# Two attention layers of a graph network: the weights of the messages read from PSUM, and turned back one place later

## The chip, the cores and the metric

The kernel runs on one core of one Trainium2 chip. The metric is the time of one execution on the device in microseconds (us). A core has five instruction streams that run beside each other and meet at semaphores: PE (matrix multiply, with its weight loads shown apart as PEld), DVE (vector), ACT (scalar), POOL and SP. Each stream takes its instructions in the order in which they are written: an instruction that waits holds up all that stand behind it on the same engine.

## The reference, cut to what matters

Four graph layers run one after the other on 3125 nodes of 256 features and 103125 edges, each with a residual. Layers 0, 1 and 3 are attention over edges, layer 2 sums messages by relation. The first two, with `s` and `t` the two ends of an edge, are

```
# layer 0: 16 heads, grouped by source
qe = q[s] * SCALE + edge_attr_18 @ Wq_rpe + bq_rpe
ke = k[t] + edge_attr_18 @ Wk_rpe + bk_rpe
compat = einsum('ehd,ehd->eh', qe, ke)
attn = segment_softmax(compat, s)          # exp(compat - max of the segment) / sum
out = segment_sum(v[t] * attn, s)

# layer 1: 8 heads, grouped by destination
scores = einsum('ehd,ehd->eh', q[dst], k[src] + ep) * scale * edge_weight
attn = segment_softmax(scores, dst)
out = segment_sum(attn * v[src], dst)      # then a projection and a feed-forward part
```

The kernel needs for each edge and head the exponential of its score less a maximum, and multiplies the edge's value row by it before the rows are summed.

## The kernel before

The edges are sorted once by source and once by destination into records of fixed places. `edge_layer` then serves layers 0, 1 and 3 (`kind` 0, 1, 3). One **step** handles 1024 edge places, 8 columns of 128 (G = 8); there are 107 steps in a layer. The steps are written out twelve to a round: round 0 stands alone, rounds 1 to 7 are a hardware loop (six jumps back), and the last 11 steps stand alone again.

A step *s* is spread over several bodies of the written order. In body *s* the engines work on steps *s* ("here"), *s*−1 (`older`), *s*−2 (`oldest`), and prepare *s*+1 (`ahead`) and *s*+2 (`beyond`). What matters for the change, with the line numbers of the profile:

- **PE `front`** (L1164, L1182, L1184) turns a row of segment numbers into PSUM, and in layer 0 two blocks of edge attributes too. ACT's `front` reads them back into `pen` (L1359) and `attr_t` (L1363), and counts `front_copied`.
- **PE `expand`** (L1209, L1212) brings the query rows to the edges, two columns at a time; DVE multiplies them with the gathered keys (`key_half` L1544 or L1549, `multiply_half` L1559) and reduces to scores (`finish_scores`).
- **PE `turn_scores`** (L1226) transposes the scores of `older` into bank 4. DVE's `scan` reads them there, finds the running maxima (L1494 to L1505), and ACT's `exponentials` takes the exponential.
- **PE `turn_back`** (L1239, L1240) transposes the exponentials and the maxima of `older` back into bank 0. ACT's `tails` (L1387) copies both behind the value rows in SBUF, and counts `tail_copied`. ACT goes on with `one_hot` (L1370, L1377), `move_sums` (L1399, L1401, L1405), a DMA of edge rows, and the next body's `part` (L1342) and `front`.
- **DVE `weigh`** (L1526) multiplies the value rows of `oldest` by the exponentials, in two halves, and counts `msg_done`. PE's `sums` (L1252) sums the weighted rows, one half after each `weigh`. In layer 1 `with_past` (L1263) adds the earlier rows of `acc`.

POOL gathers the key and value rows (L1142), SP brings the records. The order of each engine's work is that of its `body` function; nothing else schedules it. PSUM has 8 banks. Before the change the segment numbers are turned into bank 4 in layer 0, bank 0 in layer 1 and bank 5 in layer 3 (`SEG_BANK`); the attributes of layer 0 and what `turn_back` writes lie in bank 0.

Of the kernel before, what the change touches and what calls it, by code (L numbers as in the profile page):

```python
# [12 lines left out]
P = 128  # L13
N, DIM, E = 3125, 256, 103125
# [961 lines left out]
def edge_layer(nc, C, L, label, tab, q, acc, weights):  # L976


    kind, H, O, koff = L.kind, L.heads, L.order, L.koff
    MW, OW, ps = L.msg_width, L.out_width, C.psum  # L980
# [3 lines left out]
    HG = G * H  # L984
# [3 lines left out]
    HOT = F32 if kind < 3 else BF16  # L988
    BANKS = (1, 2, 5)
    LO_BANKS = (3, 3) if kind < 3 else (3, 2)  # L990
    SEG_BANK = {0: 4, 1: 0, 3: 5}[kind]
    UNROLL = 12
    ENDS = 96
    ROUNDS = -(-STEPS // UNROLL)
# [2 lines left out]
    def at(j, b):  # L997

        return lambda k, o: j * (UNROLL * k) + (b * k + o)
# [5 lines left out]
    def first_steps(j, b, n):  # L1005

        return isinstance(j, int) and j * UNROLL + b < n
# [7 lines left out]
    def after(j, b, lead):  # L1015

        if b + lead < size(j):
            return j, b + lead
        return None if isinstance(j, int) and j == ROUNDS - 1 else (j + 1, b + lead - UNROLL)
# [24 lines left out]
    with phase(nc, label) as ph:  # L1044
        rec = ph.sbuf("rec", [P, BUFS, G, RW])
        reci = rec[:].bitcast(I32)
        kv = ph.sbuf("kv", [P, BUFS, G, koff + OW])
# [17 lines left out]
        if kind == 0:  # L1065
            K = G // 2 * O.width
            w_attr = ph.sbuf("w_attr", [K, G // 2, 2 * QW])
            attr_t = ph.sbuf("attr_t", [K, 2, 2, P])
# [15 lines left out]
        front_copied = ph.sem("front_copied")  # L1084
# [25 lines left out]
        with ph.block() as block:  # L1110
# [37 lines left out]
            def _(pe):  # L1148
# [5 lines left out]
                def spread_lo(j, b, h):  # L1154

                    n = at(j, b)
                    if h == 0:
                        pe.wait_ge(cols_ready, n(1, 1))
                    if kind < 3:
                        pe.wait_ge(lo_apart, n(2, h))  # L1160
                    elif not first_steps(j, b, 1):
                        pe.wait_ge(lo_apart, n(2, h) - 1)
                    for c in range(4):
                        last = pe.matmul(ps[:, LO_BANKS[h], P * c:P * c + P], lo_b[:, 4 * h + c:4 * h + c + 1].to_broadcast([P, P]),  # L1164
                                         C.ident_b[:], start=True, stop=True)
                    last.then_inc(lo_rows, 1)

                def front(j, b):

                    n = at(j, b)  # L1170
                    spread_lo(j, b, 0)
                    if kind == 3:
                        spread_lo(j, b, 1)
                    pe.wait_ge(front_copied, n(1, 0))
                    if not first_steps(j, b, 3):
                        if kind == 0:
                            pe.wait_ge(below_done, n(1, 1) - 3)
                        if kind < 3:
                            pe.wait_ge(tail_copied, n(1, 1) - 3)
                    if kind == 0:  # L1180
                        for u in range(2):
                            pe.transpose(ps[0:K, 0, P * u:P * u + P],  # L1182
                                         rec[:, b % BUFS, 4 * u:4 * u + 4, :].rearrange("p c w -> p (c w)"), C.ident[:])
                    pe.matmul(ps[0:HG, SEG_BANK, 0:P], seg_wide[:].rearrange("p g h -> p (g h)"), C.to_next[:],  # L1184
                              start=True, stop=True).then_inc(front_turned, 1)
# [30 lines left out]
                def turn_scores(j, b):  # L1216

                    n = at(j, b)
                    pe.wait_ge(score_done, n(1, 1))
                    ahead = after(j, b, 2)  # L1220
                    if ahead and kind == 0:
                        pe.wait_ge(front_copied, at(*ahead)(1, 1))
                    if not first_steps(j, b, 1):
                        pe.wait_ge(below_done, n(1, 0))
                    pe.sem_inc(turns_begun, 1)
                    pe.transpose(ps[0:HG, 4, P:2 * P], score[:].rearrange("p g h -> p (g h)"), C.ident[:]).then_inc(score_turned, 1)  # L1226

                def turn_back(j, b):

                    n = at(j, b)  # L1230
                    pe.wait_ge(exp_done, n(1, 1))
                    pe.wait_ge(max_kept, n(1, 1))
                    ahead = after(j, b, 2)
                    if ahead and kind == 1:
                        pe.wait_ge(front_copied, at(*ahead)(1, 1))
                    if not first_steps(j, b, 1):
                        pe.wait_ge(tail_copied, n(1, 0))
                    pe.sem_inc(turns_begun, 1)
                    pe.transpose(ps[:, 0, 2 * P:2 * P + HG], expo[:], C.ident[0:HG, 0:HG])  # L1239
                    pe.transpose(ps[:, 0, 2 * P + HG:2 * P + 2 * HG], last_max[:], C.ident[0:HG, 0:HG]).then_inc(exp_turned, 1)  # L1240
# [31 lines left out]
                def body(j, b):  # L1272
                    inside = b < size(j)
                    older, oldest = lagging(j, b, 1), lagging(j, b, 2)
                    ahead, beyond = (after(j, b, 1), after(j, b, 2)) if inside else (None, None)
                    if inside:
                        expand(j, b, (2,))
                    if older:
                        turn_scores(*older)
                    if oldest:  # L1280
                        sums(*oldest, 0)
                        if kind == 1:
                            with_past(*oldest, 0)
                    if inside:
                        expand(j, b, (3,))
                    if oldest and kind == 1:
                        with_past(*oldest, 1)
                    if ahead:
                        spread_lo(*ahead, 1)
                    if older:  # L1290
                        turn_back(*older)
                    if ahead:
                        expand(*ahead, (0,))
                    if oldest:
                        sums(*oldest, 1)
                        if kind == 1:
                            with_past(*oldest, 2)
                    if ahead:
                        expand(*ahead, (1,))
                    if beyond:  # L1300
                        front(*beyond)
                    if oldest and kind == 1:
                        with_past(*oldest, 3)

                def body_by_heads(j, b):
                    inside = b < size(j)
                    older, oldest = lagging(j, b, 1), lagging(j, b, 2)
                    ahead, beyond = (after(j, b, 1), after(j, b, 2)) if inside else (None, None)
                    if older:
                        turn_scores(*older)  # L1310
                    if oldest:
                        sums(*oldest, 0)
                    if ahead:
                        expand(*ahead, None)
                    if beyond:
                        front(*beyond)
                    if older:
                        if oldest:
                            pe.wait_ge(msg_done, at(*oldest)(2, 2))
                        turn_back(*older)  # L1320
                    if oldest:
                        sums(*oldest, 1)
# [7 lines left out]
            def _(act):  # L1330
# [23 lines left out]
                def front(j, b):  # L1354
                    n = at(j, b)
                    act.wait_ge(front_turned, n(1, 1))
                    if not first_steps(j, b, 3):
                        act.wait_ge(max_kept, n(1, 0) - 2)
                    last = act.mul(pen[:, b % 3, 1:P], ps[0:HG, SEG_BANK, 1:P], BIG)  # L1359
                    if kind == 0:  # L1360
                        if not first_steps(j, b, 2):
                            act.wait_ge(at_edges, n(DU, 0) - DU)
                        last = act.copy(attr_t[:, b % 2], ps[0:K, 0, 0:2 * P].rearrange("k (h e) -> k h e", h=2))  # L1363
                    last.then_inc(front_copied, 1)

                def one_hot(j, b, between=None):
# [88 lines left out]
            def _(dve):  # L1455
# [61 lines left out]
                def weigh(j, b, h):  # L1517

                    if h == 0:
                        dve.wait_ge(tail_copied, at(j, b)(1, 1))  # L1520
                    t, r = slice(4 * h, 4 * h + 4), b % BUFS
                    v4 = kv[:, r, t, koff:koff + DIM].rearrange("p c (h d) -> p c h d", h=H)
                    exps = kv[:, r, t, koff + DIM:koff + MW]
                    if kind == 3:
                        exps = ps[:, 0, 2 * P:2 * P + HG].rearrange("p (c h) -> p c h", h=H)[:, t]
                    dve.tensor_tensor(v4, v4, bc(exps, dh), ALU.mult).then_inc(msg_done, 1)  # L1526

                def bank_of(b, m):
# [1649 lines left out]
```

## Time and profile before

| what | value |
|---|---|
| time, median of 3 runs | 8281.97 us (8277.6 to 8290.69) |
| time of the profiled execution | 8279.17 us |
| its span in the trace | 8277.3 us |
| PE busy over the span | 6112.7 us (74%) |
| DVE busy | 5202.5 us (63%) |
| ACT busy | 3760.2 us (45%) |
| POOL busy | 5207.5 us (63%) |

Shares over the whole span mix stages with different limits. The edge steps of layer 0 run from about 2390 to 3690 us of the span, those of layer 1 from about 3950 to 5310 us. What a change there is worth has to be read inside a step of these stretches: which instruction waits, and which ends last.

### The profile page before, as it was taken

How to read it: one execution, taken by the hardware profiler on the slowest of the kernel's cores; microseconds unless marked ns; L12 is line 12 of the kernel's file. 1: busy time of each engine (PE TensorE's matmuls, PEld its weight loads, DVE VectorE, ACT ScalarE, POOL GpSimd, SP SyncE). 2: the span in 40 equal slices, each digit the busy share in tenths (PEclk: the TensorE clock that was granted, in tenths of full speed). 3: DMA queues.
4: the chain of work that ended last, by engine and by line, in shares of the span. 5: the costliest groups of instructions: out<-in, count | busy, mean ns of one | idle time of the engine just before them, and what ended most of it. 6: DMA issues, size and time to landing. Idle time of an engine off the chain costs nothing. (4 is left out here: it accounts for less than half of the span.)

```text
span 8277.3 us, 147320 instructions
## 1 busy us (share of the span) xinstructions
PE 6112.7 (74%) x33956; PEld 4603.1 (56%) x33957; DVE 5202.5 (63%) x15296; ACT 3760.2 (45%) x11230; POOL 5207.5 (63%) x5160
## 2 busy tenths in 40 slices
PE   7766665666659999987898989799655555677675
PEld 7665554555546666654666666567333444455444
DVE  6787786666647777776888888721222223555556
ACT  3322222333336666662677777534000002777772
POOL 1577776777767777760766666410577774777772
PEclk9878777787779999998999999999777777888887
DMA  7511111111135555551666666511444443444442
GB/s 220 148 17 17 17 17 27 34 33 34 35 86 141 139 139 136 138 119 62 186 185 182 176 182 182 143 55 56 108 108 108 108 108 74 108 108 110 109 108 45
DMA packets 1026058, 850.07 MB, mean 103 GB/s; under 512 B 753591, under 2 KB 843109, under 8 KB 1025387
## 3 DMA queue, kind: packets, MB, share of 16 engines
q0 software_dynamic: 258592, 652.19, 28.8%
q1 hardware_dynamic: 721143, 147.68, 9.4%
q10 hardware_dynamic: 45780, 44.08, 1.6%
q8 instruction: 204, 3.34, 0.2%
q14 instruction: 339, 2.78, 0.1%
HBM read 722.89 MB, written 120.67 MB: 102 GB/s over the span
## 5 line engine op out<-in xcount | busy, mean ns | idle before, releaser
L1142 POOL DMA_INDIRECT edges_kv<-kv,edges_rec x1712 | 1878.5, 1097 | 793.1 <-issue 525.0
L1252 PE MATMUL banks<-edges_kv,edges_hot 128*128 128x288 f32 (+2 forms) x5136 | 1500.6, 441 | 335.2 <-DVE edges_kv L1526 282.6
L1252 PEld LDWEIGHTS banks<-edges_kv,edges_hot 128*128 128x128 f32 x5136 | 1027.2, 209 | 653.3 <-issue 335.3
L554 POOL DMA_INDIRECT by_src_records<-sort_by_src_rec,sort_pos_i x808 | 781.1, 967 | 478.1 <-DVE sort_pos_i L621 249.1
L1683 POOL DMA_INDIRECT edges_rows<-rel,edges_rec x856 | 810.6, 947 | 380.4 <-issue 256.9
L1142 POOL DMA_INDIRECT edges_kv<-feat,edges_rec x856 | 833.1, 973 | 271.8 <-issue 253.8
L1699 PE MATMUL banks<-edges_rows,edges_hot 128*128 128x256 f32 x1712 | 628.7, 531 | 463.6 <-DMA edges_rows<-rel,edges_rec 442.7
L554 POOL DMA_INDIRECT by_dst_records<-sort_by_dst_rec,sort_pos_i x808 | 780.8, 966 | 267.2 <-issue 232.9
L1699 PEld LDWEIGHTS banks<-edges_rows,edges_hot 128*128 128x128 f32 x1712 | 430.3, 263 | 662.1 <-issue 384.0
L1370 ACT ACTIVATE edges_off<-columns,edges_column 128x128 bf16<-128x128 f32 x2568 | 784.6, 390 | 0.0
L695 PE MATMUL banks<-sort_table,sort_hot_hi_t 128*128 128x128 f32 x3232 | 729.1, 363 | 54.2 <-DVE sort_junk L639 54.2
L690 PE MATMUL banks<-sort_hot_lo,sort_hot_hi 128*128 128x128 bf16 x1616 | 273.7, 261 | 599.4 <-ACT sort_table L594 599.1
L639 DVE SCALAR_TENSOR_TENSOR sort_junk<-banks,sort_hot_lo 128x128 bf16<-128x128 f32 x1616 | 435.0, 288 | 418.0 <-PE banks L695 409.1
L1515 DVE TENSOR_TENSOR acc<-edges_pair_sums,acc 128x288 f32 (+1 forms) x856 | 378.4, 442 | 480.2 <-DMA edges_kv<-feat,edges_rec 283.1
L1731 DVE TENSOR_TENSOR agg<-banks,agg 128x256 f32 x428 | 181.8, 425 | 767.4 <-PE banks L1699 767.3
L695 PEld LDWEIGHTS banks<-sort_table,sort_hot_hi_t 128*128 128x128 f32 x3232 | 590.5, 256 | 66.5 <-DVE sort_junk L639 64.9
L1342 ACT ACTIVATE edges_apart<-banks,minus_p 128x512 bf16<-128x512 f32 x642 | 429.3, 686 | 374.5 <-PE banks L1164 139.4
L631 DVE SCALAR_TENSOR_TENSOR sort_junk<-banks,sort_key_cur,sort_earlier 128x128 bf16<-128x128 f32 x1616 | 577.2, 414 | 5.8 <-PE banks L674 5.8
L1526 DVE TENSOR_TENSOR edges_kv<-edges_kv 128x1024 f32<-128x1024 f32 x428 | 520.4, 1216 | 3.5 <-ACT edges_kv L1387 3.5
L1212 PE MATMUL banks<-x,edges_hot_t 128*128 x1712 | 470.8, 398 | 54.5 <-issue 24.2
L2987 ACT ACTIVATE tables_square<-agg 128x1280 f32<-128x1280 f32 x5 | 6.4, 1271 | 1110.8 <-DVE agg L3051 1109.9
L690 PEld LDWEIGHTS banks<-sort_hot_lo,sort_hot_hi 128*128 128x128 bf16 x1616 | 142.0, 116 | 660.2 <-ACT sort_table L594 633.6
(436 smaller groups left out, 13402.0 us busy)
## 6 DMA issues: line engine op xcount, KB each, us to landing
edges_kv<-kv,edges_rec POOLq DMA_INDIRECT x1712
sort_feat<-in_edge_attr_dram SPq DMA_DIRECT2D x100, 256.0 KB, 3.3
rel<-tables_stage SPq DMA_DIRECT2D x100, 252.0 KB
by_dst_records<-by_dst_blank ACTq DMA_DIRECT2D x1, 17120.0 KB, 56.8
edges_rec<-by_dst_records SPq DMA_DIRECT2D x107, 160.0 KB
edges_rows<-rel,edges_rec POOLq DMA_INDIRECT x856
edges_kv<-feat,edges_rec POOLq DMA_INDIRECT x856
by_src_records<-sort_by_src_rec,sort_pos_i POOLq DMA_INDIRECT x808
```

The lines of the kernel that those rows point to most:

```text
L554: pool.indirect_dma_start(O.rec, bass.IndirectOffsetOnAxis(ap=pos_i[:, b, c:c + 1], axis=0), rec[:, b, c, :], None).then_inc(scattered[b], 16)
L631: last = dve.scalar_tensor_tensor(out=junk[:, 0, c, 0:P + mates].rearrange("p (t e) -> p t e", e=P), in0=ps[:, 4 + h, end - P - mates:end] ...
L639: dve.scalar_tensor_tensor(out=junk[:, 1, c, 0:P], in0=ps[:, 2 + c % 2, 0:P], scalar=1.0, in1=hot_lo[:, u, c, :], op0=ALU.mult, op1=ALU.mu ...
L695: pe.matmul(ps[:, 2 + c % 2, 0:P], hot_hi_t[:, u, c, :], table[:, d % 2, :], start=True, stop=True).then_inc(looked_up, 1)
L1142: pool.indirect_dma_start(kv[:, r, c, 0:koff + DIM], None, tab, bass.IndirectOffsetOnAxis(ap=reci[:, r, c, idx:idx + 1], axis=0)).then_inc ...
L1212: last = pe.matmul(out[:, c, 2 * P - QW:2 * P], hot_t[:, b % 2, 2 * m + c, :], rows, start=(kind == 1), stop=(kind == 1 or c == 1), skip_g ...
L1252: last = pe.matmul(ps[:, 6 + m % 2, 0:OW], hot[:, b % 2, c, :], kv[:, b % BUFS, c, koff:koff + OW], start=(c % 2 == 0), stop=(kind != 1 an ...
L1342: act.activation(apart[:, 4 * h:4 * h + 4, :], ps[:, LO_BANKS[h], :].rearrange("p (c e) -> p c e", c=4), ACT.Abs, bias=C.minus_p[:]).then_ ...
L1370: last = act.activation(off[:, c, :], C.columns[:, c % 2, :], ACT.Abs, bias=column[:, b % 2, c:c + 1], scale=-1.0)
L1526: dve.tensor_tensor(v4, v4, bc(exps, dh), ALU.mult).then_inc(msg_done, 1)
L1683: pool.indirect_dma_start(rows[:, b, c, :], None, tab, bass.IndirectOffsetOnAxis(ap=reci[:, b, c, idx:idx + 1], axis=0)).then_inc(gathered ...
L1699: last = pe.matmul(ps[:, m, 0:DIM], hot[:, b, c, :], rows[:, b, c, :], start=(c % 2 == 0), stop=(c % 2 == 1))
```

## The change

In layers 0 and 1 `weigh` takes the exponentials from PSUM, as layer 3 did already, and no longer from the copy in SBUF. The copy is still made, since `sums` needs it, and `weigh` still waits for it. Because DVE now reads bank 0, `turn_back` may write there only when the `weigh` of the step before is done: it gets a wait on `msg_done`, and stands behind `expand` of the next step's first columns. Bank 0 is kept for `turn_back` alone. The segment numbers (layers 0 and 1) and the attributes (layer 0) therefore go to bank 4, beside the turned scores, and the wait of layer 1 that keeps PE off a bank that ACT still reads moves from `turn_back` to `turn_scores`.

```diff
-    SEG_BANK = {0: 4, 1: 0, 3: 5}[kind]
+    SEG_BANK = 4 if kind < 3 else 5
...
                     pe.wait_ge(front_copied, n(1, 0))
-                    if not first_steps(j, b, 3):
-                        if kind == 0:
-                            pe.wait_ge(below_done, n(1, 1) - 3)
-                        if kind < 3:
-                            pe.wait_ge(tail_copied, n(1, 1) - 3)
+                    if kind < 3 and not first_steps(j, b, 3):
+                        pe.wait_ge(below_done, n(1, 1) - 3)
                     if kind == 0:
                         for u in range(2):
-                            pe.transpose(ps[0:K, 0, P * u:P * u + P],
+                            pe.transpose(ps[0:K, SEG_BANK, 2 * P + P * u:3 * P + P * u],
...
                 def turn_scores(j, b):
                     ahead = after(j, b, 2)
-                    if ahead and kind == 0:
+                    if ahead and kind < 3:
                         pe.wait_ge(front_copied, at(*ahead)(1, 1))
...
                 def turn_back(j, b):
                     pe.wait_ge(exp_done, n(1, 1))
                     pe.wait_ge(max_kept, n(1, 1))
-                    ahead = after(j, b, 2)
-                    if ahead and kind == 1:
-                        pe.wait_ge(front_copied, at(*ahead)(1, 1))
                     if not first_steps(j, b, 1):
                         pe.wait_ge(tail_copied, n(1, 0))
+                        pe.wait_ge(msg_done, n(2, 0))
...
                     if ahead:
                         spread_lo(*ahead, 1)
+                    if ahead:
+                        expand(*ahead, (0,))
                     if older:
                         turn_back(*older)
-                    if ahead:
-                        expand(*ahead, (0,))
                     if oldest:
                         sums(*oldest, 1)
...
                     if older:
-                        if oldest:
-                            pe.wait_ge(msg_done, at(*oldest)(2, 2))
                         turn_back(*older)
...
-                        last = act.copy(attr_t[:, b % 2], ps[0:K, 0, 0:2 * P].rearrange("k (h e) -> k h e", h=2))
+                        last = act.copy(attr_t[:, b % 2], ps[0:K, SEG_BANK, 2 * P:4 * P].rearrange("k (h e) -> k h e", h=2))
...
-                    exps = kv[:, r, t, koff + DIM:koff + MW]
-                    if kind == 3:
-                        exps = ps[:, 0, 2 * P:2 * P + HG].rearrange("p (c h) -> p c h", h=H)[:, t]
+                    exps = ps[:, 0, 2 * P:2 * P + HG].rearrange("p (c h) -> p c h", h=H)[:, t]
```

In layer 3 the wait on `msg_done` only moves from the body into `turn_back`; its order stays.

On PE, in one body of layer 0, this stands before the change between the second half of the numbers of the next step (`edges_lo_b`) and the second half of `sums` (`edges_kv,edges_hot`); `edges_expo` and `edges_last_max` are the two transposes of `turn_back`, `edges_w_attr` and `q` are `expand`:

```order
L1164 MATMUL banks<-ident_b,edges_lo_b 128x128 x4
L1239 MATMUL banks<-ident,edges_expo 128x128
L1240 MATMUL banks<-ident,edges_last_max 128x128
L972 ISA
L972 TENSOR_LOAD by_src_duo_block
L1204 REGISTER_ALU
L1209 MATMUL banks<-edges_w_attr,edges_attr_t 128x512
L1212 REGISTER_ALU
L1212 ISA
L1212 MATMUL banks<-q,edges_hot_t 128x128 x2
L1247 REGISTER_ALU
```

And this stands there after it, with the line numbers of the changed kernel:

```order
L1164 MATMUL banks<-ident_b,edges_lo_b 128x128 x4
L972 ISA
L972 TENSOR_LOAD by_src_duo_block
L1201 REGISTER_ALU
L1206 MATMUL banks<-edges_w_attr,edges_attr_t 128x512
L1209 REGISTER_ALU
L1209 ISA
L1209 MATMUL banks<-q,edges_hot_t 128x128 x2
L1234 MATMUL banks<-ident,edges_expo 128x128
L1235 MATMUL banks<-ident,edges_last_max 128x128
L1242 REGISTER_ALU
```

The two transposes have moved behind one `expand` and now stand right ahead of the second half of `sums`.

On PE in one body of layer 1, before (`x` is the query table here, `acc,ident` is `with_past`, the `edges_score` row is `turn_scores`):

```order
L1226 MATMUL banks<-ident,edges_score 64x128
L1252 MATMUL banks<-edges_kv,edges_hot 128x272 x4
...
L1263 MATMUL banks<-acc,ident 128x272
L1164 MATMUL banks<-ident_b,edges_lo_b 128x128 x4
L1239 MATMUL banks<-ident,edges_expo 128x64
L1240 MATMUL banks<-ident,edges_last_max 128x64
L972 TENSOR_LOAD by_dst_duo_block
L1212 REGISTER_ALU
L1212 ISA
L1212 MATMUL banks<-x,edges_hot_t 128x256 x2
L1252 MATMUL banks<-edges_kv,edges_hot 128x272 x4
```

And after:

```order
L1223 MATMUL banks<-ident,edges_score 64x128
L1247 MATMUL banks<-edges_kv,edges_hot 128x272 x4
...
L1258 MATMUL banks<-acc,ident 128x272
L1164 MATMUL banks<-ident_b,edges_lo_b 128x128 x4
L972 TENSOR_LOAD by_dst_duo_block
L1209 REGISTER_ALU
L1209 ISA
L1209 MATMUL banks<-x,edges_hot_t 128x256 x2
L1234 MATMUL banks<-ident,edges_expo 128x64
L1235 MATMUL banks<-ident,edges_last_max 128x64
L1247 MATMUL banks<-edges_kv,edges_hot 128x272 x4
```

Here too the two transposes moved behind `expand`; the place of `turn_scores` is the same, only the wait that it carries is new. DVE, ACT, POOL and SP keep their order.

## Rows read from the trace of the kernel before

**Rows 1.** Busy time of each engine in a stretch of layer 1.

```profile
core 0: us, PE busy (x) PEld busy (x) DVE busy (x) ACT busy (x) POOL busy (x), PEclk, DMA share, GB/s
...
4400.00:4800.00 400.00, 363.32 (x1689) 266.94 (x1687) 348.73 (x505) 307.07 (x826) 270.18 (x250) 0.98 0.64 179
```

**Rows 2.** All instructions of L1526 (weigh); durations in ns, min/median/max.

```profile
L1526 DVE TENSOR_TENSOR edges_kv<-edges_kv x428: 1210/1216/1284, 2405.8 to 5298.2; 128x1024 f32<-128x1024 f32 x143
L1526 DVE TENSOR_TENSOR edges_kv<-edges_kv,banks x214: 1201/1214/1222, 7043.9 to 8140.9; 128x1024 f32<-128x1024 f32 x107
```

**Rows 3.** PE in one step of layer 0: start, duration, in brackets idle before.

```profile
2881.75 0.30 PE L1226 MATMUL banks<-ident,edges_score 128*128 128x128 f32 x1 [0.23 <-issue]
2882.09 2.18 PE L1252 MATMUL banks<-edges_kv,edges_hot 128*128 128x288 f32 x8
...
2885.64 0.28 PE L1239 MATMUL banks<-ident,edges_expo 128*128 128x128 f32 x1
...
2887.89 2.21 PE L1252 MATMUL banks<-edges_kv,edges_hot 128*128 128x288 f32 x8 [0.56 <-DVE edges_kv L1526]
...
2893.61 0.30 PE L1226 MATMUL banks<-ident,edges_score 128*128 128x128 f32 x1 [0.23 <-issue]
```

**Rows 4.** DVE in the same step of layer 0.

```profile
2880.78 1.21 DVE L1526 TENSOR_TENSOR edges_kv<-edges_kv 128x1024 f32<-128x1024 f32 x1
...
2886.62 1.22 DVE L1526 TENSOR_TENSOR edges_kv<-edges_kv 128x1024 f32<-128x1024 f32 x1
```

**Rows 5.** ACT in the same step of layer 0.

```profile
2887.45 0.36 ACT L1387 COPY edges_kv<-banks 128x256 f32<-128x256 f32 x1
...
2893.14 0.36 ACT L1363 COPY edges_attr_t<-banks 96x256 f32<-96x256 f32 x1
```

**Rows 6.** All instructions of L1226 (turn_scores) in layer 1, first and last start.

```profile
L1226 PE MATMUL banks<-ident,edges_score x107: 270/273/421, 3960.0 to 5290.8; 128*64 128x128 f32 x107
```

**Rows 7.** PE in one step of layer 1.

```profile
4447.64 0.27 PE L1226 MATMUL banks<-ident,edges_score 128*64 128x128 f32 x1
...
4459.52 0.27 PE L1226 MATMUL banks<-ident,edges_score 128*64 128x128 f32 x1
```

**Rows 8.** ACT in the same step of layer 1 and the next.

```profile
4449.07 0.26 ACT L1359 ACTIVATE edges_pen<-banks 64x127 f32<-64x127 f32 x1
...
4452.11 0.39 ACT L1399 COPY acc<-banks 128x272 f32 x1 [0.91 <-PE banks L1263]
...
4454.47 0.26 ACT L1387 COPY edges_kv<-banks 128x128 f32<-128x128 f32 x1
...
4460.98 0.26 ACT L1359 ACTIVATE edges_pen<-banks 64x127 f32<-64x127 f32 x1
```

**Rows 9.** DVE in the same step of layer 1.

```profile
4451.80 1.22 DVE L1526 TENSOR_TENSOR edges_kv<-edges_kv 128x1024 f32<-128x1024 f32 x1
```

**Rows 10.** PE around one jump back of the loop in layer 1.

```profile
4686.59 0.27 PE L1226 MATMUL banks<-ident,edges_score 128*64 128x128 f32 x1
...
4703.73 0.42 PE L1226 MATMUL banks<-ident,edges_score 128*64 128x128 f32 x1
```

**Rows 11.** ACT around the same jump.

```profile
4702.73 0.26 ACT L1359 ACTIVATE edges_pen<-banks 64x127 f32<-64x127 f32 x1
```

**Rows 12.** PE behind two pauses, one in layer 0 and one in layer 1.

```profile
2965.07 2.03 PE L1209 MATMUL banks<-edges_w_attr,edges_attr_t 96*128 96x512 f32 x2 [1.86 <-issue]
...
4678.21 0.72 PE L1263 MATMUL banks<-acc,ident 126*128 x2 [1.51 <-ACT acc L1399]
```

**Rows 13.** PE's busy time and granted clock in 2 us behind each of these pauses.

```profile
2966.00:2968.00 2.00, 1.96 (x6) 0.50 0.52 169
...
4680.00:4682.00 2.00, 2.00 (x10) 1.00 0.66 193
```

**Rows 14.** POOL's gathers: layers 0 and 1, then layer 3 (busy us, mean ns, idle).

```profile
L1142 POOL DMA_INDIRECT edges_kv<-kv,edges_rec x1712 | 1878.5, 1097 | 793.1 <-issue 525.0
...
L1142 POOL DMA_INDIRECT edges_kv<-feat,edges_rec x856 | 833.1, 973 | 271.8 <-issue 253.8
```

**Rows 15.** What DVE's L1549 (layer 1) waited for: us in total, times.

```profile
  DMA edges_kv<-kv,edges_rec: 42.3, 41
```

## The prediction

> **What bounds the kernel now.** I first looked at the busy shares inside a stretch of each of the two layers, then at one ordinary step of each on PE, DVE and ACT side by side, following each wait to the row that ends it. In layer 1, PE works 363 of 400 us, DVE 349 and ACT 307 [rows 1]: nothing has much room, so an added wait will show unless it falls into the small pause of the engine concerned.
>
> In layer 0 a step takes 2893.61 − 2881.75 = 11.86 us from one `turn_scores` to the next [rows 3]. PE pauses twice: 0.56 us before the second half of `sums`, until `weigh` ends, and 0.23 us before `turn_scores`. The page calls the second "issue", but ACT's copy of the attributes ends at 2893.14 + 0.36 = 2893.50 [rows 5] and `turn_scores` starts 0.11 us later: this is the wait on `front_copied`. So a ring holds the step together: PE's `turn_scores` starts `sums` and `expand`, these let ACT go on to `tails` (2887.45), then come `one_hot`, `move_sums`, `part` and `front`, and ACT's `front` releases the next `turn_scores`, 2893.61 − 2887.45 = 6.16 us after `tails` began. The reader is to see that ACT is 45% busy over the whole span and is nevertheless a part of the ring here.
>
> In layer 1 the same step takes 4459.52 − 4447.64 = 11.88 us [rows 7]. Here `turn_scores` doesn't wait for ACT: it starts at 4447.64, and ACT's `front` of the same body (`pen`) ends only at 4449.07 + 0.26 = 4449.33 [rows 8]. That is 1.69 us later.
>
> **The change part by part.**
>
> *`weigh` reads PSUM.* A half takes 1216 ns with both operands in SBUF and 1214 ns in layer 3, where the exponentials come from PSUM [rows 2]: 0. Nor can it start earlier, because it still waits for `tails`. By the Trainium skill, page "SBUF — State Buffer", section "SBUF: two separate sides", a vector instruction with two SBUF inputs and a GpSimd instruction that reads SBUF exclude each other at a shared port pair; reading one operand from PSUM would then free POOL, and I set this rule against the rows among the rivals. By the row the term is 0, by the rule it is a gain for POOL of which the step sees at most what it waits for gathers.
>
> *`turn_back` behind `weigh` and `expand`, layer 0.* Before, the two transposes ran at 2885.64, in PE's shadow time, and ACT took `tails` as soon as it came there, at 2887.45. Now they wait for the second `weigh`, which ends at 2886.62 + 1.22 = 2887.84 [rows 4]. Measured on the rows, PE starts 0.05 us after `weigh`'s end (2887.89); then a weight load ahead of the first transpose and the first transpose's slot, about 0.11 each, then the second with 0.27 us; ACT begins soon after. I take 0.53 us in all: `tails` at 2888.37, 0.92 us late. One thing comes back. In the old step the first half of `sums` starts at 2882.09, 0.34 us after `turn_scores`, because the first `weigh` ends only at 2880.78 + 1.21 = 2881.99. With a longer step that `weigh` is done before `turn_scores`, so `sums`, and all that follows up to the second `weigh`, come 0.21 us earlier in the step. So +0.92 − 0.21 = +0.71 us per step: the ring is then 5.70 + 0.71 + 6.16 = 12.57 us. What is late next is `one_hot` and all behind it on ACT, and through `front_copied` the next `turn_scores`; `sums` itself also moves back by the two transposes, some 0.23 us, but arrives before that wait ends and costs nothing. 106 steps follow a first one: 106 × 0.71 = 75 us. Bounds: 106 × 0.92 = 98 without what comes back; 106 × 0.55 = 58 if the two transposes answer in 0.37 us. I keep 75, near the middle, since both the late end and the early start stand in rows.
>
> *Layer 1: the wait moves from `turn_back` to `turn_scores`.* In `turn_back` it was free: the `pen` row was long done. In `turn_scores` it is not. PE now stands until `pen` is finished plus the 0.11 us seen in layer 0, and behind it stand, in order, both halves of `sums`, `with_past`, `expand` and `front`. ACT can't use the time: it has to wait for `with_past`, as the row at 4452.11 shows (idle 0.91 us for L1263), and from there it works almost without a pause to the next `pen`. So the new ring goes from `turn_scores` through `sums`, `expand` and `with_past` to ACT's `move_sums`, `part`, `tails`, `one_hot`, `move_sums`, the DMA, `part` and `pen`: from 4447.64 to 4460.98 + 0.26 = 4461.24, that is 13.60 us, and 13.71 with the answer. DVE waits for the turned scores too, and has then about 2 us more of a pause per step.
>
> The moved `turn_back` costs nothing here: the second `weigh` ends at 4451.80 + 1.22 = 4453.02 [rows 9], and ACT takes `tails` only at 4454.47 [rows 8]. The cover is 1.45 us less the 0.53 of above; were it gone, each 0.1 us would cost 106 × 0.1 = 11 us.
>
> How many steps pay? The 107 starts run from 3960.0 to 5290.8 [rows 6]: 106 intervals with a mean of 12.55 us. At the six jumps back nothing is added: there `turn_scores` starts at 4703.73 after 17.14 us [rows 10], and `pen` is ready at 4702.99 [rows 11]. The other 100 have a mean of (1330.8 − 6 × 17.1) / 100 = 12.28 us, which is 0.40 above the ordinary step: irregular waits. If the longer ring hides all of them, it costs 13.71 − 12.28 = 1.43 us; if none, 13.71 − 11.88 = 1.83 us. I take 1.63: 100 × 1.63 = 163 us, bounds 143 and 183.
>
> *PE's clock.* In layer 1 PE comes to `turn_scores` some 12.0 us after the last one (the 11.88 of the old step and about a tenth for the moved transposes) and now pauses about 13.71 − 12.0 = 1.7 us there in one piece. Behind a pause of 1.86 us in layer 0 the granted clock was 0.50, which is 1.2 GHz, and behind one of 1.51 us in layer 1 it stayed at 1.00, 2.4 GHz [rows 12, 13]. The new pause lies between. A fall hits the part of the ring that runs on PE, 4452.11 − 4447.64 = 4.47 us; it would add between nothing and 4.47 us, and I take half, 2.2 us, since the low clock comes and goes inside this time. The number of falls can be anything from 0 to 100; I take 15, because 1.7 is within 0.2 us of either row: 33 us, bounds 0 and 220.
>
> *Free edits.* `front` loses the wait on `tail_copied` of layers 0 and 1 and has one on `below_done`; both were long past, since PE reaches `front` after `sums`. The attributes in another bank are the same copies. Layer 3 has the same waits in the same places: 0.
>
> **The sum**, against the profiled execution's 8279.17 us (2.8 us under the median shown): 8279 + 75 + 163 + 33 = 8550 us, which is 3.3% slower. A change of 0.2%, 17 us, is about what a measurement of this kernel can tell from none.
>
> **The rivals.**
>
> *Clock falls in most steps of layer 1.* For it: the pause comes back every step, behind smaller ones. Against: the 1.51 us row. With 55 to 100 falls, 8279 + 75 + 163 + (121 to 220) = 8638 to 8737 us. 15%.
>
> *Only layer 0 pays.* If ACT's chain in layer 1 shortens as soon as PE stands (for example its DMA or `move_sums` come earlier), the wait of 1.69 us is absorbed: 8279 + 75 = 8354 us. Against: ACT pauses only 0.91 us in that chain, for the same PE. 6%. *Only layer 1 pays*, when ACT's `tails` has cover in layer 0 that the rows don't show: 8279 + 163 + 33 = 8475 us, within the range; 8%.
>
> *Nothing measurable.* Both waits fall into pauses: 8279 ± 17 us. Against: the pauses of PE in the ring are 0.56 and 0.23 us, the waits 0.92 and 1.69. 5%.
>
> *Faster.* POOL's gathers take 1097 ns each in layers 0 and 1, and 973 ns in layer 3, where `weigh` has one operand in PSUM [rows 14]. If that difference is the second SBUF operand, gathers become ready earlier and DVE's 42.3 us of waiting for them in layer 1 [rows 15] go: 8279 − 42 = 8237 us. That is the way the skill's rule on the shared port pair would have it. It decides only if the two new waits cost together under 42 us, 0.2 us per step over 212 steps. Against: they are four and eight times that, the gathers also differ in row size, and any step that is longer hides this wait anyway. 4%.
>
> **How the numbers follow.** The forecast case, both rings longer and at most half of the steps with a clock fall, has 62%, and 8480 to 8640 us as its own range. The range that should hold the time 8 times in 10 goes from 8440, below which lie only-layer-0, no change and faster (15%), to 8690, above which lies a part of the clock rival (5%). Slower by over 0.2%: 62 + 15 + 6 + 8 = 91%; within: 5%; faster: 4%.
>
> **What the profile after would show.** Right, if in layer 0 the start of L1234 (`turn_back`) lies right behind the end of the second `weigh`, ACT's `tails` shows an idle time for PE, and the step is 12.4 to 12.8 us. Right for layer 1, if PE idles 1.5 to 1.9 us before `turn_scores`, released by ACT's `pen`, the step is 13.6 to 14.2 us, and DVE's idle before the first scan grows by about that. Layer 3 and all else keep their times. The prediction is wrong if ACT's chain from `with_past` to `pen` is shorter than 9 us after the change, if `weigh` changes its 1.21 us, or if the granted clock of the layer 1 stretch falls from 0.98 to below 0.85.

## The result and the profile after

The changed kernel takes 8545.06 us (median of 8 runs, 8538.23 to 8548.58); the kernel before takes 8282.26 us (median of 8). The ratio is 1.0318, 95% interval 1.0306 to 1.0329: 263 us slower. The forecast was 8550 us. The profiled execution took 8553.68 us with a span of 8551.8 us, which is 274.5 us more than the span before.

Where the time went is read first from the first and the last start of `turn_scores` in each layer (L1223 after, L1226 before). Between the two lie 106 steps. For layer 0, before and then after:

```profile
L1226 PE MATMUL banks<-ident,edges_score x107: 272/301/448, 2393.9 to 3687.8; 128*128 128x128 f32 x107
```

```profile
L1223 PE MATMUL banks<-ident,edges_score x107: 273/301/447, 2394.2 to 3776.4; 128*128 128x128 f32 x107
L1223 PE MATMUL banks<-ident,edges_score x107: 269/271/421, 4050.8 to 5559.9; 128*64 128x128 f32 x107
```

Layer 0 lasts 1382.2 us instead of 1293.9: 88 us, 0.83 us per step (12.21 to 13.04 on the mean). Layer 1, the second row after, lasts 1509.1 us instead of the 1330.8 of [rows 6]: 178 us, 1.68 us per step (12.55 to 14.24). Together that is 266 of the 274.5 us. The rest is in layer 3, whose 106 steps took 1107.9 us after and 1099.3 before; the experiment on the place of `turn_back` below leaves layer 3 as it was and has 1112.8 there, so this is scatter between executions.

**An ordinary step of layer 0.** On PE (start, duration, line; in brackets the idle time before), answering to [rows 3]:

```profile
2929.20 0.30 PE L1223 MATMUL banks<-ident,edges_score 128*128 128x128 f32 x1 [0.97 <-issue]
2929.34 2.18 PE L1247 MATMUL banks<-edges_kv,edges_hot 128*128 128x288 f32 x8
...
2935.33 0.30 PE L1234 MATMUL banks<-ident,edges_expo 128*128 128x128 f32 x1 [0.92 <-DVE edges_kv L1517]
...
2935.58 2.11 PE L1247 MATMUL banks<-edges_kv,edges_hot 128*128 128x288 f32 x8
...
2941.94 0.30 PE L1223 MATMUL banks<-ident,edges_score 128*128 128x128 f32 x1 [0.98 <-issue]
```

The second `weigh` on DVE in the same step, answering to [rows 4]:

```profile
2933.87 1.21 DVE L1517 TENSOR_TENSOR edges_kv<-edges_kv,banks 128x1024 f32<-128x1024 f32 x1
```

And ACT, answering to [rows 5]; the first row is `tails`, the second the copy that ends `front`:

```profile
2935.78 0.37 ACT L1380 COPY edges_kv<-banks 128x256 f32<-128x256 f32 x1 [0.98 <-PE banks L1235]
...
2941.48 0.36 ACT L1356 COPY edges_attr_t<-banks 96x256 f32<-96x256 f32 x1
```

The reader is to follow the ring: `turn_scores` starts, `sums` follows 0.14 us later (0.34 before), `weigh` ends at 2933.87 + 1.21 = 2935.08, `turn_back` answers at 2935.33, and `tails` starts at 2935.78 and now shows an idle time of 0.98 us for PE that it did not have before. From there to the next `turn_scores` it is 2941.94 − 2935.78 = 6.16 us, exactly as before. The step has 12.74 us instead of 11.86.

**An ordinary step of layer 1**, PE, answering to [rows 7]:

```profile
4560.03 0.27 PE L1223 MATMUL banks<-ident,edges_score 128*64 128x128 f32 x1 [1.57 <-issue]
...
4573.94 0.27 PE L1223 MATMUL banks<-ident,edges_score 128*64 128x128 f32 x1 [1.67 <-issue]
```

ACT in the same step, answering to [rows 8], and DVE's first scan of the next step:

```profile
4559.68 0.26 ACT L1352 ACTIVATE edges_pen<-banks 64x127 f32<-64x127 f32 x1
...
4564.70 0.39 ACT L1392 COPY acc<-banks 128x272 f32 x1 [0.91 <-PE banks L1258]
...
4567.07 0.26 ACT L1380 COPY edges_kv<-banks 128x128 f32<-128x128 f32 x1
...
4573.58 0.26 ACT L1352 ACTIVATE edges_pen<-banks 64x127 f32<-64x127 f32 x1
```

```profile
4574.24 0.41 DVE L1487 TENSOR_TENSOR_SCAN edges_run_max<-edges_pen,banks 64x128 f32<-64x128 f32 x1 [2.54 <-PE banks L1223]
```

PE's pause is called "issue" here as in [rows 3], but `pen` ends at 4573.58 + 0.26 = 4573.84 and `turn_scores` starts 0.10 us later, in this step as in the one before it (4559.94, then 4560.03). DVE stands for 2.54 us behind it, where in the step of [rows 7] it stood for 0.66:

```profile
4447.95 0.41 DVE L1494 TENSOR_TENSOR_SCAN edges_run_max<-edges_pen,banks 64x128 f32<-64x128 f32 x1 [0.66 <-PE banks L1226]
```

The step has 13.91 us here and 13.82 in most of its neighbours, where [rows 7] has 11.88.

### The profile page after: what moved, and what is told of

It reads as the page before. It is cut to its first block and busy times, and to the rows that moved or that the text cites. A ratio compares the mean times of both kernels' runs of the same rounds, so it can differ in the third digit from the quotient of the medians.

```text
span 8551.8 us, 147402 instructions
## 1 busy us (share of the span) xinstructions
PE 6176.6 (72%) x33956; PEld 4616.6 (54%) x33957; DVE 5209.2 (61%) x15296; ACT 3785.6 (44%) x11230; POOL 5083.3 (59%) x5160
## 5 line engine op out<-in xcount | busy, mean ns | idle before, releaser
L1142 POOL DMA_INDIRECT edges_kv<-kv,edges_rec x1712 | 1754.0, 1025 | 1186.1 <-issue 637.3
L1247 PE MATMUL banks<-edges_kv,edges_hot 128*128 128x288 f32 (+2 forms) x5136 | 1541.6, 450 | 208.6 <-DVE edges_kv L1517 183.1
L1517 DVE TENSOR_TENSOR edges_kv<-edges_kv,banks 128x1024 f32<-128x1024 f32 x642 | 777.8, 1212 | 20.1 <-ACT edges_kv L1380 13.1
```

Of the source, the lines that this page charges most:

```text
L1142: pool.indirect_dma_start(kv[:, r, c, 0:koff + DIM], None, tab, bass.IndirectOffsetOnAxis(ap=reci[:, r, c, idx:idx + 1], axis=0)).then_inc ...
L1247: last = pe.matmul(ps[:, 6 + m % 2, 0:OW], hot[:, b % 2, c, :], kv[:, b % BUFS, c, koff:koff + OW], start=(c % 2 == 0), stop=(kind != 1 an ...
```

## The experiments

Mean steps below are the distance of the first and last `turn_scores` of a layer over 106, as above; ratios are against runs of the kernel before on the same chip in the same session, with 95% intervals. The kernel before took 8271.82 us beside the first four experiments (the layers apart, the operand, the bank), 8290.05 beside the place of `turn_back`, `front` ahead of `part`, `pen` early and the earlier `move_sums`, and 8273.29 beside the other three.

**The change in layer 0 alone.** Every hunk of the change that bears on layers 0 and 1 is bound to `kind == 0`; layer 3 keeps its moved wait. One hunk, against the kernel before:

```diff
+                    if ahead and kind == 0:
+                        expand(*ahead, (0,))
                     if older:
                         turn_back(*older)
-                    if ahead:
+                    if ahead and kind == 1:
                         expand(*ahead, (0,))
```

> The change in layer 0 alone; layer 1 as before. Theory (two rings, each closed by one added wait): layer 0 pays what its 106 steps show in the changed kernel, 106 x (13.04 - 12.21) = 88 us, so 8282 + 88 = 8370 us, layer 1 at its old 12.55 us per step. Rival (reading the exponentials from PSUM or the shared banks slow the steps in both layers about evenly): 8282 + 131 = 8413 us.

Measured: 8362.0 us, 1.0109 (1.0092 to 1.0126); mean steps 13.05 and 12.60 us. 90 us over the kernel before, and layer 1 keeps its step.

**The change in layer 1 alone**, bound to `kind == 1` in the same way.

> The change in layer 1 alone; layer 0 as before. Theory: 106 x (14.24 - 12.55) = 178 us, so 8282 + 178 = 8460 us, with layer 0 at 11.86 us per step. Rival (evenly): 8413 us.

Measured: 8452.05 us, 1.0225 (1.0207 to 1.0242); mean steps 12.22 and 14.21 us: 180 us. The two losses are independent, and 90 + 180 = 270 us is the whole.

**The operand back in SBUF**, everything else as in the changed kernel:

```diff
-                    exps = ps[:, 0, 2 * P:2 * P + HG].rearrange("p (c h) -> p c h", h=H)[:, t]
+                    exps = kv[:, r, t, koff + DIM:koff + MW]
+                    if kind == 3:
+                        exps = ps[:, 0, 2 * P:2 * P + HG].rearrange("p (c h) -> p c h", h=H)[:, t]
```

> The changed kernel, but weigh takes its exponentials from SBUF in layers 0 and 1, as before; every wait and bank of the change stays. Theory: the operand costs nothing, 8545 us within 8. Rival (the PSUM operand or DVE on bank 0 is what costs): 8282 us. Second rival (a shared port: with two SBUF inputs weigh holds up POOL): gathers return from 1025 ns to the 1097 ns of before, and the time is 8545 us or more.

Measured: 8552.42 us, 1.034 (1.0323 to 1.0357); the interval overlaps that of the changed kernel, and the steps are the same (13.06 and 14.24 us). What the change is named after has no effect on the time that these runs can tell. POOL's gathers in the stretch 2450 to 3600 us of layer 0, before, after, and in this experiment (busy us, mean ns, idle):

```profile
L1142 POOL DMA_INDIRECT edges_kv<-kv,edges_rec x753 | 842.7, 1119 | 308.7 <-issue 219.6 <-PE banks L1252 89.0
```

```profile
L1142 POOL DMA_INDIRECT edges_kv<-kv,edges_rec x699 | 670.7, 960 | 478.4 <-PE banks L1247 243.4 <-issue 234.9
```

```profile
L1142 POOL DMA_INDIRECT edges_kv<-kv,edges_rec x699 | 702.9, 1006 | 447.4 <-issue 231.2 <-PE banks L1247 216.1
```

In layer 0 a gather became 159 ns shorter with the change. Of this, 46 ns belong to the operand in PSUM; the other 113 are there with the operand in SBUF as well, so they come with the rest of the change; what of it does this was not taken apart. In layer 1 the gathers did not become shorter: 1081 ns before (4000 to 5250 us), 1093 after and 1110 with the operand back in SBUF (4100 to 5500 us). None of it reaches the end: the steps of this experiment are those of the changed kernel, and POOL idles 447 us or more of these 1150.

**Only the bank and the wait, in layer 1.** The kernel before, with its segment numbers of layer 1 in bank 4; `weigh` still reads SBUF, and `turn_back` keeps its place:

```diff
-    SEG_BANK = {0: 4, 1: 0, 3: 5}[kind]
+    SEG_BANK = {0: 4, 1: 4, 3: 5}[kind]
...
                     ahead = after(j, b, 2)
-                    if ahead and kind == 0:
+                    if ahead and kind < 3:
                         pe.wait_ge(front_copied, at(*ahead)(1, 1))
```

> The kernel before with one thing of the change in layer 1: the segment numbers go to bank 4, so turn_scores waits for ACT's front and turn_back no longer does. Weigh reads SBUF, turn_back keeps its old place and has no wait on weigh. Theory: this wait alone is layer 1's whole loss, 8282 + 178 = 8460 us, PE idle about 1.65 us before every turn_scores. Rival (turn_back behind weigh is what costs in layer 1 as in layer 0): 8282 us.

```profile
L1226 PE MATMUL banks<-ident,edges_score x107: 268/271/422, 3959.6 to 5462.1; 128*64 128x128 f32 x107
```

Measured: 8449.93 us, 1.0218 (1.0201 to 1.0235); the row gives 1502.5 / 106 = 14.17 us per step. That is 178 us of the 180 of the run with layer 1 alone, so this one wait is layer 1's whole loss. The edit also gives PE's `front` a wait on `below_done`; the run with two buffers below keeps that wait too and loses nothing in layer 1. The Trainium skill, page "PSUM — Partial Sum Buffer", section "PSUM bank collisions raise a hardware error", asks for semaphores by bank and group of 32 partitions, or more simply by bank, and not by address. `turn_scores` and the segment numbers lie in the same 64 partitions in layer 1, so the wait comes with the choice of the bank. No run here leaves the guard out, so none shows such a collision; what the guard costs in this place is the row above.

**Only the place of `turn_back`, in layer 0.** The kernel before, with `turn_back` behind `expand`, and without the wait for `weigh`:

```diff
+                    if ahead and kind == 0:
+                        expand(*ahead, (0,))
                     if older:
                         turn_back(*older)
-                    if ahead:
+                    if ahead and kind == 1:
                         expand(*ahead, (0,))
```

> The kernel before, but in layer 0 turn_back stands behind expand of the next step's first columns, without the wait on weigh; weigh reads SBUF. Theory: ACT's tails comes at most 0.1 us later, so at most 106 x 0.1 = 10 us: 8282 to 8292 us, and it is the wait and not the place that costs. Rival (the place alone delays tails): 8282 + 88 = 8370 us.

Measured: 8289.72 us against 8290.05, ratio 0.9999 (0.9989 to 1.0009), steps 12.22 and 12.59 us. So the place costs nothing, and the operand cost nothing above. What is left of the layer 0 run is the wait for `weigh` in front of `turn_back` and the attributes' move to bank 4. No run has the wait alone; the trace puts it on the wait, as PE idles 0.92 us there for `weigh`, and `turn_scores` had its wait for ACT's `front` before the change too.

**The ring made shorter: `front` ahead of `part` on ACT**, in layers 0 and 1 of the changed kernel:

```diff
                     if ahead:
+                        if kind < 3:
+                            front(*ahead)
                         part(*ahead, 0)
...
-                        front(*ahead)
+                            front(*ahead)
```

> The changed kernel, but in layers 0 and 1 ACT does its front ahead of the first part of each body instead of behind it: the answer that turn_scores waits for comes 0.58 us earlier, with the same work on every engine. Theory (rings that close over ACT's front): layer 0 goes from 12.75 to about 12.3 us per step, where PE and DVE close the ring, layer 1 from 13.82 to 13.23, and the pause of 1.65 us falls to 1.05, too short for the clock falls: 8545 - 48 - 59 - 22 = 8416 us. Rival (the loss is PE's own extra work or slower operands): 8545 us.

Measured: 8439.15 us, 1.0178 (1.0161 to 1.0195); mean steps 12.56 and 13.60 us. In layer 1 `turn_scores` starts 13.30 us apart in ordinary steps, and in these no fall of the clock follows its pause. From 1.0318 to 1.0178 some 116 us came back, where 129 were expected. No work was taken away: `part` was only moved from in front of the answer that PE waits for to behind it, and the ordinary steps became shorter by 0.52 us in both layers (12.75 to 12.23 and 13.82 to 13.30 us).

**`pen` a whole body earlier in layer 1:**

```diff
+                    if beyond and kind == 1:
+                        front(*beyond)
                     if oldest:
...
-                        front(*ahead)
+                        if kind != 1:
+                            front(*ahead)
```

> The changed kernel, but in layer 1 ACT does front of the step after next at the end of its body, ahead of the last move_sums. Then pen is ready some 11.5 us after turn_scores, before PE comes there at 12.0 us. Theory: the whole loss of layer 1 comes back although bank, wait and PSUM operand stay: 8545 - 178 = 8367 us, up to 8380. Rival (bank 4 or the operand cost by themselves): 8545 us.

Measured: 8441.61 us, 1.0177 (1.016 to 1.0194); layer 1's mean step is 13.15 us. This missed: 8367 was expected. Most of the steps written out ahead of the loop do have 11.77 us, but inside the loop an ordinary step takes about 13.1. `turn_scores` no longer waits there; the row has no pause:

```profile
4567.46 0.27 PE L1223 MATMUL banks<-ident,edges_score 128*64 128x128 f32 x1
```

What does wait is ACT, and behind it PE (what waits, for what: us in total, times, longest us; 4250 to 5400 us):

```profile
ACT acc L1392 <- DMA ends<-edges_pair_sums: 84.2, 65, 1.9
...
PE banks L1258 <- ACT acc L1392: 82.5, 75, 1.8
```

In the kernel before (4250 to 5200 us) the same wait was almost nothing:

```profile
ACT acc L1399 <- DMA ends<-edges_pair_sums: 3.8, 2, 2.7
```

ACT may write `pair_sums` again only when the DMA of the edge rows has read it. With `pen` in front of `move_sums`, the DMA starts later against the next `move_sums`, and a second ring closes.

**The same with two buffers for the edge rows, used in turn:**

```diff
+                    kept = pair_sums2 if b % 2 else pair_sums
+                    out = ends_odd if kind == 1 and b % 2 else ends_out
...
-                        act.dma_start(ends_rows[:, bass.ds(n(PAIRS, 0), PAIRS), :], pair_sums[BN:P]).then_inc(ends_out, 16)
+                        act.dma_start(ends_rows[:, bass.ds(n(PAIRS, 0), PAIRS), :], kept[BN:P]).then_inc(out, 16)
```

> e7_pen_early with one thing more: in layer 1 the edge rows that move_sums sends to DRAM are kept in two buffers in turn, so that the next step's move_sums does not wait for the DMA of the last (84 us of ACT's time in e7_pen_early). Theory (that wait took the place of the one removed): the rest of layer 1's loss comes back, 8545 - 178 = 8367 us, up to 8380, ratio 1.011. Rival (bank 4 or the PSUM operand keep costing about 63 us in layer 1): as e7_pen_early, ratio 1.018.

```profile
L1225 PE MATMUL banks<-ident,edges_score x107: 270/273/421, 4048.7 to 5379.4; 128*64 128x128 f32 x107
```

Measured: 8362.33 us, 1.0101 (1.0085 to 1.0118): 1330.7 us for layer 1, as the 1330.8 of [rows 6]. All of layer 1's loss is gone, with the bank, the wait and the operand in PSUM kept. So the wait itself is free once what it waits for comes early enough, and what is left is layer 0. The second buffer by itself had little to win: in the kernel before, the wait for it is the 3.8 us above.

**The ring of layer 0 in the kernel before.** If [rows 3] show a ring, it can be cut without the change: DVE does the first half of `weigh` ahead of everything else in its body, and ACT `front` ahead of `part`:

```diff
+                        if kind == 0:
+                            front(*ahead)
                         part(*ahead, 0)
...
+                    if oldest and kind == 0:
+                        weigh(*oldest, 0)
                     if inside:
```

> The kernel before with the two edits of e10_rings01 in layer 0 alone (first weigh at the start of DVE's body, ACT's front ahead of part); layer 1 as before. From the trace of e10_rings01, where layer 0 took 11.49 us per step on average against 12.21, theory: 8282 - 76 = 8206 us, ratio 0.991. Rival (the gain of e10_rings01's layer 0 only moves gathers and shows up as a loss in layer 1): 8282 us.

```profile
L1226 PE MATMUL banks<-ident,edges_score x107: 272/273/449, 2392.3 to 3616.4; 128*128 128x128 f32 x107
```

Measured: 8204.56 us, 0.9916 (0.99 to 0.9933): 69 us faster than the kernel before, and faster than either kernel. The mean step of layer 0 is 1224.1 / 106 = 11.55 us instead of 12.21, an ordinary one 11.16 instead of 11.86. Layer 1 keeps 12.55. What each of the two moves gives was not taken apart.

**The same, and `move_sums` earlier in layer 1** (after the fourth of the eight columns of `one_hot`):

```diff
+                        if between and c == 3:
+                            move_sums(*between, (2,))
                     last.then_inc(off_ready, 1)
-                    if between:
-                        move_sums(*between, (2,))
```

> The kernel before, with its rings shortened and nothing of the change. Layer 0: DVE does the first weigh at the start of its body, while it would wait for expand, and ACT does front ahead of part; both remove what turn_scores and the first sums wait for, ring 5.93 + 5.49 = 11.42 instead of 11.86 us, 106 x 0.44 = 47 us. Layer 1: ACT takes the third move_sums after four of the eight columns of one_hot, so PE's last with_past does not wait its 0.35 us: 100 x 0.35 = 35 us. Theory: 8282 - 82 = 8200 us. Rival (PE or DVE bounds the steps by its own work, not the ring): 8282 us.

Measured: 8287.56 us, 0.9997 (0.9988 to 1.0007); mean steps 11.49 and 13.20 us. This missed: 8200 was expected. Layer 0 gained 76 us, layer 1 lost 68. Two waits of layer 1 grew (4250 to 5200 us):

```profile
DVE edges_kv L1552 <- DMA edges_kv<-kv,edges_rec: 48.7, 56, 2.0
...
ACT acc L1399 <- DMA ends<-edges_pair_sums: 34.4, 29, 2.0
```

In the kernel before they have 22.6 and 3.8 us in these 950. The second is that of `pair_sums` again.

**This one with two buffers**, by the edit of above.

> e10_rings01 with the two buffers for the edge rows in layer 1. Theory (its layer 1 lost to the DMA wait what the earlier move_sums gave): layer 1 comes to the 11.9 us of an ordinary step or a little less, and the whole to 8282 - 76 - 20 = 8186 us. Rival (the wait for gathers, 48.7 us in a stretch of 950 us of e10_rings01, is what holds layer 1 then): 8250 us.

Measured: 8217.66 us, 0.9933 (0.9916 to 0.9949); mean steps 11.47 and 12.61 us. The loss in layer 1 is gone, so it was the buffer's; but the earlier `move_sums` gains nothing, and this expectation missed by 32 us. One wait is there that the kernel before hardly has (0.8 us in the same 950): PE's first `sums` now waits for `one_hot`, in whose middle ACT does the earlier `move_sums`.

```profile
PE banks L1254 <- ACT edges_hot L1379: 32.6, 64, 1.2
```

Over the some 77 steps of these 950 us that is 0.4 us per step, about the 0.35 that the move was to give. No run took this wait away, so what bounds layer 1 here is not settled.

## Why the prediction was right, and which terms were off

**Layer 0.** Forecast +0.71 us per ordinary step and 75 us; measured 12.74 − 11.86 = 0.88 in the step shown, 0.83 on the mean, and 88 us. The parts: the early start of `sums` came (0.14 instead of 0.34 us behind `turn_scores`, 0.20 of the forecast 0.21), and the way from `tails` to the next `turn_scores` kept its 6.16 us. The mis-sized term is the answer from `weigh`'s end to `tails`: 2935.78 − 2935.08 = 0.70 us, where "I take 0.53 us in all" stood. The first transpose starts 0.25 us behind `weigh`, where 0.16 was assumed (the 0.05 of `sums` in [rows 3] and a weight load of 0.11); the second starts 0.14 us behind the first, not 0.11, and ACT another 0.04 us behind the second's 0.27. The weight load itself starts at 2935.30, so most of the 0.25 us passes before it. Why these transposes answer later than `sums` did was not tried and stays open. The 88 us lie within the bounds given.

**Layer 1.** Forecast 13.71 us for an ordinary step, measured 13.82. Forecast 163 us for the wait and 33 for the clock, 196 in all; measured 178, of which 22 go to the clock (below) and 156 to the wait. ACT's way from `with_past` to the end of `pen` kept its length, 4573.84 − 4564.70 = 9.14 us against 9.13. The wait, its place and its price within its bounds stood as forecast, and the experiment with the bank alone shows that it is the one cause. `turn_back` costs nothing here, as forecast: it starts at 4565.80 and ACT takes `tails` only at 4567.07.

```profile
4565.80 0.27 PE L1234 MATMUL banks<-ident,edges_expo 64*128 64x64 f32 x1
```

**The clock.** Forecast 15 falls of 2.2 us, 33 us. There were 13 steps in which the eight `sums` behind the pause took 3.3 to 3.8 us; the slow ones right behind the jumps back are there before the change too. A step with one takes 15.51 us (below) instead of 13.82, so 1.69 us each and 22 us together. The 15 was a choice between two rows, so that 13 came is luck as much as reason; the size of one was taken 0.5 us too large. PE in one such step:

```profile
4512.78 0.27 PE L1223 MATMUL banks<-ident,edges_score 128*64 128x128 f32 x1 [1.75 <-issue]
4512.93 3.68 PE L1247 MATMUL banks<-edges_kv,edges_hot 128*128 128x272 f32 x8
...
4528.29 0.27 PE L1223 MATMUL banks<-ident,edges_score 128*64 128x128 f32 x1 [1.68 <-issue]
4528.44 2.07 PE L1247 MATMUL banks<-edges_kv,edges_hot 128*128 128x272 f32 x8
```

The same eight `sums` take 3.68 us behind the first pause and 2.07 behind the second. The granted clock, in 2 us behind each pause (PE's busy time, count, clock, share of the DMA engines, GB/s), was 0.50, which is 1.2 GHz, and 1.00, which is 2.4 GHz:

```profile
4514.00:4516.00 2.00, 2.00 (x6) 0.50 0.63 197
...
4528.00:4530.00 2.00, 1.71 (x8) 1.00 0.34 107
```

**The sum.** That the total came within 5 us of the forecast is luck in part: layer 0 cost 13 us more than forecast, layer 1 with its clock 18 us less, and the two nearly cancel.

**What was forecast at nothing.** `weigh` takes as long from PSUM as from SBUF: 1216 ns for all 428 before [rows 2], and after, over layers 0, 1 and 3:

```profile
L1517 DVE TENSOR_TENSOR edges_kv<-edges_kv,banks x642: 1202/1211/1222, 2405.5 to 8415.0; 128x1024 f32<-128x1024 f32 x161
```

**The rivals.** *Clock falls in most steps* fell: 13 of some 100, and the granted clock of a stretch of layer 1 is 0.96, against 0.98 in [rows 1]:

```profile
4500.00:4900.00 400.00, 333.55 (x1453) 234.21 (x1452) 301.06 (x441) 266.34 (x708) 244.18 (x222) 0.96 0.58 158
```

*Only one layer pays* and *nothing measurable* fell with the two runs of one layer each. *Faster* fell as well, though a part of its mechanism is there. The Trainium skill, page "SBUF — State Buffer", section "SBUF: two separate sides", has a vector instruction with two SBUF inputs and a GpSimd instruction that reads SBUF block each other at a shared port pair. The trace agrees with that in direction, and in size by 46 ns of a gather in layer 0: 960 ns against 1006 at the same pace. The 42.3 us that DVE waited for gathers in layer 1 [rows 15] did go, to 5.2:

```profile
  DMA edges_kv<-kv,edges_rec: 5.2, 3
```

But it was the longer step that hid them, as the prediction had it, and not the operand: with the operand back in SBUF they are 6.3 us, and in the run with `pen` early and two buffers, where the operand is in PSUM and layer 1 has its old pace, they are back:

```profile
  DMA edges_kv<-kv,edges_rec: 36.5, 37
```

## What to carry to other kernels

Price an added wait by the ring of engines that it closes, not by how busy the waiting engine is: follow what the awaited instruction itself waits for until you come back to the start, and add the row durations. A choice of a PSUM bank is a choice of waits, since a kernel that guards its banks keeps PE off all of one while another engine still reads it; here it was worth 178 us to keep a copy of a few rows apart from the bank that starts the next step. When you cut a ring, look at once for the next wait that could take its place (here a DMA that still reads a buffer) and remove its cause too; where it is the order within a body that makes the ring, as in layer 0, a few lines moved were worth 69 us.

## What was not expected

Behind equal pauses the granted clock sometimes fell and sometimes not. Behind 1.76 us at 4213.71 `sums` took its 2.07 us; behind 1.51 us at 4700.44 it took 3.61:

```profile
4213.71 0.27 PE L1223 MATMUL banks<-ident,edges_score 128*64 128x128 f32 x1 [1.76 <-issue]
4213.95 2.07 PE L1247 MATMUL banks<-edges_kv,edges_hot 128*128 128x272 f32 x8
...
4700.44 0.27 PE L1223 MATMUL banks<-ident,edges_score 128*64 128x128 f32 x1 [1.51 <-issue]
4700.59 3.61 PE L1247 MATMUL banks<-edges_kv,edges_hot 128*128 128x272 f32 x8
```

So the length of the pause in front alone does not decide it, and the forecast's argument from two pauses of 1.86 and 1.51 us gave about the right number by luck as much as by reason. Unexpected too was that in layer 0 a gather's 159 ns hung more on the rest of the change (113 ns) than on the operand (46 ns).
